# Attention probabilities at half their value, each transposed twice into the same PSUM columns

### What is the reference?

```python
scores = jnp.einsum('bhsk,bhtk->bhst', q, k) / jnp.sqrt(jnp.float32(D_K))   # 125 x 125 for each sequence and head
attn = jax.nn.softmax(scores, axis=-1)
o = jnp.einsum('bhst,bhtk->bhsk', attn, v)
```

### What does the change do?

`invert` doubles the row sums in place before it takes the reciprocal, so `normalise` writes probabilities of half their value. `turn_p` sends every block through TensorE twice in transpose mode, into the same PSUM columns; the second pass accumulates onto the first.

```diff
@@ turn_p on TensorE
                             for q in range(4):
-                                mm = nc.tensor.transpose(bank(nth, "turn_p", i)[0:S, q * S:(q + 1) * S], probs[:, i % 2, q],
-                                                         ident[0:S, 0:S])
+                                for half_sum in range(2):
+                                    mm = nc.tensor.matmul(bank(nth, "turn_p", i)[0:S, q * S:(q + 1) * S],
+                                                          probs[:, i % 2, q], ident[0:S, 0:S], start=(half_sum == 0),
+                                                          stop=(half_sum == 1), is_transpose=True)
                             mm.then_inc(s_tile, 1)
@@ invert on VectorE
                                 dve.wait_ge(s_probs, past[s_probs] + i - 1)
+                            link(nc.vector.tensor_scalar(row_sum[:, i % 2, :], row_sum[:, i % 2, :], 2.0, None, ALU.mult))
                             nc.vector.reciprocal(row_inv[:, i % 2, :], row_sum[:, i % 2, :]).then_inc(s_row_inv, 1)
```

### What did one profiled run look like?

One profiled execution on the slowest core, in us unless ns is written; L12 is line 12 of the kernel. 1 busy time (PEld: TensorE's weight loads), 2 busy tenths in 40 slices (PEclk: granted clock), 3 DMA queues, 4 the chain that ended last, 5 costly groups with the idle time before them and its releaser, 6 DMA issues. The chain is left out here.

```text
span 2811.9 us, 28248 instructions
## 1 busy us (share of the span) xinstructions
PE 2493.0 (89%) x8396; PEld 1364.8 (49%) x8396; DVE 2261.3 (80%) x2250; ACT 1798.3 (64%) x3275; POOL 1748.2 (62%) x852
## 2 busy tenths in 40 slices
PE   5879799899989899898999979899899979999675
PEld 3534354454545355454544545454455535455233
DVE  4169597988979599897979869897987969799794
ACT  1364586867677576766758656675867658675552
POOL 0057485766758566685757558575766847576582
PEclk7879799999989899898999989899998979899887
DMA  3035243434434343453434345343434524253450
GB/s 124 0 109 126 64 118 92 131 77 126 117 85 121 87 113 84 117 121 82 120 95 121 75 115 125 82 120 90 126 74 120 122 68 122 72 137 89 114 127 16
DMA packets 160436, 282.92 MB, mean 101 GB/s; under 512 B 18113, under 2 KB 159105, under 8 KB 159506
## 3 DMA queue, kind: packets, MB, share of 16 engines
q1 hardware_dynamic: 151426, 271.78, 37.5%
q10 hardware_dynamic: 8848, 9.22, 1.1%
HBM read 271.71 MB, written 9.22 MB: 100 GB/s over the span
## 5 line engine op out<-in xcount | busy, mean ns | idle before, releaser
L561 POOL TENSOR_TENSOR work<-du,b_rows 128x1000 f32<-128x1000 f32 x512 | 1193.7, 2354 | 130.5 <-PE y_acc L827 69.5
L827 PE MATMUL y_acc<-work,ident 128*128 128x500 f32 x2048 | 999.7, 625 | 43.2 <-POOL work L573 23.8
L1011 DVE TENSOR_TENSOR_SCAN decay<-decay,work 128x1000 f32<-128x1000 f32 x384 | 855.2, 2234 | 60.1 <-ACT decay L649 31.9
L649 ACT ACTIVATE decay<-delta,neg_a 128x500 f32<-128x500 f32 x1024 | 647.7, 672 | 279.0 <-DVE work L1020 243.0
L827 PEld LDWEIGHTS y_acc<-work,ident 128*128 128x128 f32 x2048 | 399.5, 203 | 483.3 <-issue 406.2
L573 POOL TENSOR_TENSOR work<-work,c_rows 128x1000 f32<-128x1000 f32 x128 | 296.0, 2313 | 304.8 <-DVE work L1011 304.8
L1020 DVE TENSOR_TENSOR work<-decay,c_rows 128x1000 f32<-128x1000 f32 x384 | 455.9, 1194 | 6.2
L1011 DVE TENSOR_TENSOR_SCAN work<-decay,work 128x1000 f32<-128x1000 f32 x128 | 286.1, 2235 | 33.2 <-ACT decay L649 32.9
L702 ACT ACTIVATE region_pre<-ring,neg_max 125x125 f32<-125x125 f32 x256 | 89.6, 366 | 275.4 <-DVE neg_max L1150 238.2
L968 PE MATMUL ring<-region_pre,w_in 128*128 128x500 f32 x512 | 232.7, 599 | 31.2 <-ACT gate L754 30.5
L948 PE MATMUL ring<-h,w_f 128*128 128x500 f32 x512 | 232.3, 595 | 1.9 <-ACT h L726 0.7
(11 more groups left out here) (147 smaller groups left out, 2964.8 us busy)
## 6 DMA issues: line engine op xcount, KB each, us to landing
b_rows<-bc_scratch SPq DMA_DIRECT2D x512, 250.0 KB, 3.6
c_rows<-bc_scratch SPq DMA_DIRECT2D x512, 250.0 KB, 4.1
out<-h ACTq DMA_DIRECT2D x16, 500.0 KB
region_mlp<-in_f_nat SPq DMA_DIRECT2D x1, 1024.0 KB
work<-in_up SPq DMA_DIRECT2D x1, 1024.0 KB, 9.6
work<-in_down SPq DMA_DIRECT2D x1, 1024.0 KB, 11.7
region_pre<-in_f_t SPq DMA_DIRECT2D x1, 1024.0 KB, 12.2
w_f<-in_f SPq DMA_DIRECT2D x1, 1024.0 KB, 12.2
```

Of the source, the lines that this page charges most:

```text
L561: nc.gpsimd.tensor_tensor(work[:, f % W_SLOTS], du[:, HT * h:HT * h + HT, :], b_rows[:, f % B_SLOTS].unsqueeze(1).to_broadcast([P, HT, T]) ...
L649: ins_ = nc.scalar.activation(decay[:, f % DA_SLOTS, m * T:(m + 1) * T], delta[:, HT * h + m], ACT.Exp, scale=neg_a[:, HT * h + m, n:n + 1])
L827: ins_ = nc.tensor.matmul(y_acc[m][:, 0:T], ident[:, :], work[:, (past[s_term] + j) % W_SLOTS, m], start=(j % NS == 0), stop=last, skip_gr ...
L1011: nc.vector.tensor_tensor_scan(w if j in POOL_READS else a, a, w, 0.0, ALU.mult, ALU.add).then_inc(s_state, 1)
```

### What were the times without the change?

| | |
|---|---|
| device time, median of 2 runs | 2822.86 us (2817.54 to 2828.19) |
| the profiled execution: its own time | 2813.81 us |
| the profiled execution: span of the trace | 2811.9 us |
| mean granted TensorE clock | 0.909 |
| PE (TensorE matmul) | 2493.0 us, 89% |
| DVE (VectorE) | 2261.3 us, 80% |
| ACT (ScalarE) | 1798.3 us, 64% |
| POOL (GpSimd) | 1748.2 us, 62% |
| DMA, mean | 101 GB/s |

### What happened to the run time?

New time over old: 1.0213, so slower.

The changed kernel took 2890.63 us (2 runs, 2889.56 to 2891.70) against 2822.86 us: +67.8 us, a ratio of 1.0213 with a 95% interval of 1.018 to 1.0246. Timed again beside more runs of the kernel before it gave 1.0178 (1.0125 to 1.0231). So it is about 2% slower; both intervals hold 1.02, so whether it is over 2% stays open.

The account below looks back on a forecast made before the run. The prediction took TensorE, with the latency between engines feeding it, to bound the kernel where the change acts. Its terms, 36 us for passes plus 5 us for VectorE minus 3 us for waits, gave 38 us, 2861 us, range 2834 to 2888 us.

Parts of the forecast that it names:

- the sum: Whole kernel: 36 us for TensorE passes plus 5 us for VectorE minus 3 us for waits, 38 us longer.
- the VectorE term: Added VectorE operation per tile, between exponentials and transposes: 0.17 us each, 11 us in all, half counted, 5 us.
- one record of a like operation: Profile row of a VectorE operation like the added one on 125 x 4 elements, taken as its price: 0.17 us.
- The latency of the probabilities: Chain from exponentials to transposes: the added operation is on the path for tiles whose probabilities TensorE waits for.
- The TensorE term: Transposes in the attention: four more passes per tile, at most 3.0 us a step, 48 us; three quarters taken, 36 us.
- took off 3 us: Whole change: some added time vanishes where TensorE waits anyway, for the patches or for ScalarE; 3 us less.
- The other side: Longer transposes overlap waits for VectorE, later TensorE start betters the interleaving: 2820 us; within 2% had chance 0.83.
- Slower by over 2%: Second transpose passes as slow as the 1.21 us group in most steps: 77 us, giving 2900 us; chance 0.15.

### Why was the prediction right about the direction and wrong about the cause?

It forecast 2861 us, 38 us more, with a range of 2834 to 2888 us. The median was 2890.63 us, just above that range; the measured ratio puts the time at 2883 us (1.0213 x 2822.86), inside it. The increase of 67.8 us (60.9 us when timed again) is still well over the 38 us of the sum, and the sum is not further off only because two errors of opposite sign cancelled in part. That is luck.

**The main cause.** The doubling of the row sums, 64 VectorE operations on 125 x 4 elements, is what costs. Alone it made the kernel 44.7 us slower (2869.49 against 2824.82 us); doubled transposes alone made it 12.0 us slower (2836.80 us); both, 60.9 us. With the doubling written as a reduction, same output, the whole change cost 20.2 us. The doubling of the row sums costs so much because it waits behind GpSimd's long operations and makes VectorE late, and a late VectorE makes its other small operations wait in the same way.

**The step that failed: the VectorE term.** The prediction took 0.17 us from one record of a like operation, 11 us in all, and counted half, 5 us. It measured 580 ns in the mean, 37.1 us in all: 29 of its 64 executions took 0.82 to 1.17 us, and the 14 of these beside a lone GpSimd product of 128 x 1000 elements each ended 0.01 to 0.03 us after it. Alone it made the kernel 44.7 us slower, more than its own time. The evidence stood in the profile before: `neg_max`, the softmax's negated row maxima and the record's own group, had a mean of 524 ns over 64, not 170. These are its durations (min/median/max) and the GpSimd operation that ran where the prediction's record of 0.17 us stands, at 999.96 us:

```profile
L1150 DVE TENSOR_SCALAR neg_max<-row_max x64: 169/170/2282, 58.9 to 2485.9; 125x4 f32<-125x4 f32 x64
```

```profile
999.43 1.65 POOL L587 TENSOR_TENSOR root<-var_in,half 125x8 f32<-125x8 f32 x1 [14.83 <-DVE var_in L1068]
```

The longest `neg_max` lasted about as long as a whole GpSimd product (2313 to 2354 ns in the mean), and the record was no warning, as it stood beside `root`, a GpSimd operation behind which `neg_max` never waited (14 of 14 took 0.17 us). A single timeline row was taken for the price of a group. VectorE's delay then made unchanged operations wait behind GpSimd as well (the layer norm's `denom` from 189 to 1255 ns, `neg_max` from 524 to 631 ns), so VectorE gained 70.7 us for one small operation in each of 64 tiles. The delay alone does this, as the run shows in which the doubling was replaced by a reduction over 105 reads of each value, 571 ns long without any wait: there `neg_max` took 674 and `denom` 952 ns, against 454 and 455 ns with the short reduction of 150 ns.

**What bounds the kernel.** The prediction named TensorE, as it was busy for 39.91 of 40 us behind the attention. The runs say that VectorE's queue decides more. These are VectorE's busy time and the span of the profiled executions, the transposes doubled in all of them. The last column is the median time of the kernel before, measured beside each:

| doubling of the row sums | VectorE busy us | span us | kernel before us |
|---|---|---|---|
| none | 2248.4 | 2831.2 | 2824.82 |
| reduction, 150 ns | 2269.6 | 2843.6 | 2824.82 |
| tensor_scalar, 584 ns | 2336.8 | 2883.2 | 2824.82 |
| tensor_scalar behind the reciprocal, 560 ns | 2330.9 | 2887.9 | 2836.07 |
| reduction, 571 ns | 2335.2 | 2886.0 | 2836.07 |

From the first to the third row 88.4 us of VectorE come with 52.0 us of span, about 0.59 each. The last two rows were taken where the kernel before was 11 us slower, so their spans are not to be set against the first three; their ratios to it are 1.0153 and 1.0143. The second row's is 1.0072 (1.0038 to 1.0105) and the last row's 1.0143 (1.0113 to 1.0174). Between these two kernels only the length of one VectorE operation differs.

VectorE's lateness shows in GpSimd's idle time: it multiplies scan results by `c_rows`, and waits for VectorE's scan to give them. The same group in three kernels: before, with the doubled transposes alone, and after.

```profile
L573 POOL TENSOR_TENSOR work<-work,c_rows 128x1000 f32<-128x1000 f32 x128 | 296.0, 2313 | 304.8 <-DVE work L1011 304.8
```

```profile
L573 POOL TENSOR_TENSOR work<-work,c_rows 128x1000 f32<-128x1000 f32 x128 | 296.0, 2313 | 310.1 <-DVE work L1013 310.1
```

```profile
L573 POOL TENSOR_TENSOR work<-work,c_rows 128x1000 f32<-128x1000 f32 x128 | 295.3, 2307 | 356.6 <-DVE work L1013 356.6
```

The wait moved by 5 us for the doubled transposes and by 52 us for the whole change. No run shows whether the lost time passes through this wait or through another that VectorE's delay lengthens.

**The latency of the probabilities.** The prediction placed the operation in the chain from exponentials to transposes. With the operation behind the reciprocal and its result unused, that chain did not hold it and the kernel still took 47.9 us more than the kernel before (ratio 1.0153, 1.0107 to 1.0200, against 1.0178, 1.0125 to 1.0231, with it in the chain). So the chain is at most the smaller part of the cost: the medians leave some 13 us for it, and the overlapping intervals leave open whether that is real.

**The TensorE term.** The passes were sized well: four more a tile were forecast at 36 us, and the transposes' busy time went from 51.6 to 86.5 us, 34.9 us more. That this would lengthen the kernel one for one was wrong: 12.0 us (interval of the ratio 1.0000 to 1.0079, so 0 to 22 us). TensorE's high busy share did not make it the limit, and where the prediction took off 3 us for passes hidden in waits, some 23 of the 34.9 us did not show. Part of that may be luck: in that kernel VectorE was 12.9 us less busy than before, with shorter waits of `neg_max` behind GpSimd. On top of the doubled row sums the passes cost 16.2 us (2885.68 against 2869.49 us). How much they cost with VectorE's share held equal was not isolated.

**The other side.** The prediction's way to an unchanged time, through better interleaving, did not come about for the whole change, though the doubled transposes alone came within 12 us of it. Slower by over 2% had a chance of 0.15 and was tied to slow second passes; the measured time lies about at that bound (ratios 1.0213 and 1.0178), and the passes were not slow.

### What carries over to other kernels?

Price a small VectorE operation by its group's mean and maximum, not by one record: a mean of 524 ns over a median of 170 ns says that some of its records wait for something, and here it was GpSimd. Then count that its delay can push other operations into the same wait: one that was busy for 37.3 us added 58.4 us to VectorE. Beside a busy GpSimd a form without that wait can pay: a reduction over two reads of each value replaced a multiplication and gave back 40.7 us. An engine's busy share of 89% does not say that its work is on the path; a run that adds work to one engine alone does. And compare runs of different occasions by their ratios: here the unchanged kernel alone moved by 11 us between two.

### What did the runs show of the hardware?

- A `tensor_scalar` from SBUF to SBUF on 125 x 4 float32 elements took 151 to 1172 ns. In the 14 cases of 64 in which it was stretched beside a lone GpSimd product on 128 x 1000 elements it ended 0.01 to 0.03 us after it. Beside GpSimd's power on 125 x 8 elements, 1.65 us long, another `tensor_scalar` of that shape took 0.17 us in 14 cases of 14. The reciprocal of the same shape took 177 to 180 ns each time (145 to 180 ns in the kernel before), and a reduction from 8 to 4 elements 144 to 161 ns, one of them in the middle of a 2.29 us GpSimd operation.
- A VectorE operation with two inputs in SBUF, `denom`, waited in the same way: 152 to 2276 ns in the kernel after.
- In transpose mode the accumulating second passes ran at the pace of the first: 8 passes in 1.04 us where 4 took 0.60 us, at a granted clock of 1.00 (2.4 GHz), and 8 in 2.04 us where 4 took 1.21 us, at 0.50 (1.2 GHz).
